# Start-up of a graph layer: diag's loads first, par multiplied into diag on GpSimd, W's loads on ScalarE's queue

**Trace summary.** One profiled execution on the slowest core, in us unless ns is written; L12 is line 12 of the kernel. 1 busy time (PEld: TensorE's weight loads), 2 busy tenths in 40 slices (PEclk: granted clock), 3 DMA queues, 4 the chain that ended last, 5 costly groups with the idle time before them and its releaser, 6 DMA issues.

```text
span 381.9 us, 9917 instructions
## 1 busy us (share of the span) xinstructions
PE 368.6 (97%) x4094; PEld 169.8 (44%) x4094; DVE 276.1 (72%) x270; ACT 214.8 (56%) x423; POOL 159.8 (42%) x165
## 2 busy tenths in 40 slices
PE   5898999999999999999999999999999999999993
PEld 5863555545545453334333433333343333636451
DVE  4898864998676776933993698299549936987536
ACT  4738854957646647208914870694189049663332
POOL 3799823614516426144106413260623246048005
PEclk9899999999999999999999999999999999999997
DMA  7999999999999999993899599959969995930003
GB/s 239 350 350 350 351 349 348 349 349 349 349 348 348 348 348 348 309 313 115 277 347 349 182 351 349 340 190 345 348 218 319 348 348 181 344 111 2 3 2 139
DMA packets 106080, 107.92 MB, mean 283 GB/s; under 512 B 2376, under 2 KB 104776, under 8 KB 106056
## 3 DMA queue, kind: packets, MB, share of 16 engines
q1 hardware_dynamic: 105760, 107.55, 88.0%
q10 hardware_dynamic: 296, 0.02, 0.1%
HBM read 106.25 MB, written 1.31 MB: 282 GB/s over the span
## 4 chain that ended last, share of the span: by engine, by line
PE 93%; DVE 3%; ACT 2%; DMA 1%; ACTq 0%; issue 0%; POOL 0%; POOLq 0%
PE banks L733 37%; PE banks L721 23%; PE banks L703 22%; PE banks L745 9%; PE banks L693 2%; DMA at<-in_L_gnn_diag_i_dram 1%; DVE a_in L635 1%; ACT tT_q L424 1%; DVE var L627 1%; PE banks L810 1%; PE banks L683 0%; DVE at L505 0%; DVE a_in L639 0%; DVE t_rep L567 0%; DVE std L633 0%
## 5 line engine op out<-in xcount | busy, mean ns | idle before, releaser
L547 DVE STREAM_TRANSPOSE at<-a_in 128x1024 f32<-128x1024 f32 x160 | 183.6, 1207 | 30.2 <-issue 23.7
L299 POOL TENSOR_TENSOR moved<-a_in,zero_sb 32x512 f32<-32x512 f32 x120 | 123.6, 1030 | 187.9 <-DMA a_in<-in_adj_dram 180.2
L733 PE MATMUL banks<-at,t_rep 32*64 32x512 f32 x2560 | 140.9, 589 | 1.5 <-DVE t_rep L567 1.5
L412 ACT COPY moved<-a_in 32x512 f32<-32x512 f32 x200 | 123.1, 615 | 13.5 <-DMA a_in<-in_adj_dram 8.7
L733 PEld LDWEIGHTS banks<-at,t_rep 32*64 32x64 f32 x2560 | 55.5, 132 | 84.8 <-issue 82.5
L703 PE MATMUL banks<-a_in,e_sb 128*64 128x256 f32 x800 | 88.6, 380 | 0.2 <-DMA a_in<-in_adj_dram 0.2
L721 PE MATMUL banks<-a_in,e_sb 128*64 128x512 f32 x400 | 86.7, 592 | 0.0
L424 ACT COPY tT_q<-tT_sb 32x256 f32<-32x256 f32 x160 | 64.5, 403 | 21.9 <-DVE tT_sb L560 18.5
L703 PEld LDWEIGHTS banks<-a_in,e_sb 128*64 128x64 f32 x800 | 56.8, 137 | 34.6 <-issue 6.6
L417 ACT COPY tT_hi<-banks 64x256 f32<-64x256 f32 x20 | 7.4, 368 | 105.1 <-PE banks L721 65.7
L721 PEld LDWEIGHTS banks<-a_in,e_sb 128*64 128x64 f32 x400 | 28.7, 137 | 57.3 <-issue 57.3
(11 more groups left out here) (51 smaller groups left out, 93.8 us busy)
## 6 DMA issues: line engine op xcount, KB each, us to landing
a_in<-in_adj_dram SPq DMA_DIRECT2D x100, 1024.0 KB, 10.1
resid<-in_x_dram SPq DMA_DIRECT2D x5, 256.0 KB, 4.6
out_dram<-a_in SPq DMA_DIRECT2D x5, 256.0 KB, 2.1
at<-in_L_gnn_W_u_dram SPq DMA_DIRECT2D x2, 16.0 KB, 3.6
at<-in_L_gnn_W_i_dram SPq DMA_DIRECT2D x2, 16.0 KB, 3.5
at<-in_L_gnn_par_u_dram ACTq DMA_DIRECT2D x1, 0.0 KB
at<-in_L_gnn_par_i_dram ACTq DMA_DIRECT2D x1, 0.0 KB
at<-in_L_gnn_diag_u_dram ACTq DMA_DIRECT2D x1, 8.0 KB, 4.0
```

Source lines behind the costliest of these rows:

```text
L299: gp.tensor_tensor(dst, src, zero, ALU.subtract).then_inc(last_moved[b], 1)
L412: s.copy(dst, src).then_inc(last_moved[b], 1)
L547: v.transpose(dst, src).then_inc(turned[b][g], TURN // 2)
L733: ins = t.matmul(acc[h * D:(h + 1) * D, a, :], t_rep[a * Q:(a + 1) * Q, b, (k - a) % KQ, :], rows, start=(begin and k == 0), stop=(end and ...
```

**Old kernel.**

| what | value |
|---|---|
| median time | 382.24 us |
| profiled execution: its own time / its span | 383.83 us / 381.9 us |
| TensorE matmul busy | 368.6 us (97%) |
| VectorE / ScalarE / GpSimd busy | 276.1 / 214.8 / 159.8 us |
| adjacency loads | 100 of 1,024 KB, 10.1 us from issue to landing |
| TensorE idle before the first turn / before the second turn | 1.50 / 0.79 us, both until GpSimd's multiply by diag |
| granted TensorE clock, 2 to 12 us | 1.00 |
| granted TensorE clock, 12-13, 13-14, 14-15, 15-16, 16-17 us | 0.52, 0.50, 0.50, 0.78, 1.00 |

**Reference program.**

```python
h = maximum(layernorm(x), 0)                       # x: 5120 x 64, float32
u = par_u[0]*par_u[1] * (diag_u[:, None]*h[:2048] @ W_u) + h[:2048]
i = par_i[0]*par_i[1] * (diag_i[:, None]*h[2048:] @ W_i) + h[2048:]
e = concatenate([u, i])
g = adj @ (adj.T @ e)                              # adj: 5120 x 5120, float32
x = x + (g - mean(g)) * rsqrt(var(g) + 1e-5) * gamma + beta + h
```

**Modification.** diag's two loads are queued before par's, and no longer behind the zeroing of `row0`. W's four loads move from SyncE's queue (between x and the adjacency) to ScalarE's, behind gamma and beta. The copy of par out of PSUM goes from VectorE to ScalarE, behind relu and square of chunk 0; the products of par and the scaling of diag go from VectorE to GpSimd. VectorE's five centrings follow one another. The warm-up transposes go from 10, 14, 6 to 14, 10, 8.

```diff
-WARM_UP = (10, 14, 6)
+WARM_UP = (14, 10, 8)
...
@@ sync
-                sp.wait_ge(w2_zeroed, 2)
-                for w2, w in ((w2_u, w_u), (w2_i, w_i)):
-                    sp.dma_start(w2[0:D, 0:D], w).then_inc(w_landed, 16)
-                    sp.dma_start(w2[D:P, D:P], w).then_inc(w_landed, 16)
...
@@ gpsimd
+                pool.wait_ge(par_copied, 1)
+                for j in range(2):
+                    gp.tensor_tensor(par2_sb[:, j:j + 1], par_sb[:, 2 * j:2 * j + 1], par_sb[:, 2 * j + 1:2 * j + 2],
+                                     ALU.mult).then_inc(par2_made, 1)
+                pool.wait_ge(diag_landed, 16 * 2)
+                pool.wait_ge(par2_made, 2)
+                for j, (lo, hi) in enumerate(((0, USER_TILES), (USER_TILES, TILES))):
+                    gp.tensor_tensor(diag_sb[:, lo:hi], diag_sb[:, lo:hi],
+                                     par2_sb[:, j:j + 1].to_broadcast([P, hi - lo]), ALU.mult).then_inc(diag_made, 1)
                 pool.wait_ge(diag_made, 2)
...
@@ scalar
+                act.dma_start(diag_sb[:, 0:USER_TILES], diag_u.rearrange("(p r) -> p r", p=P)).then_inc(diag_landed, 16)
+                act.dma_start(diag_sb[:, USER_TILES:TILES], diag_i.rearrange("(p r) -> p r", p=P))\
+                    .then_inc(diag_landed, 16)
                 act.wait_ge(row0_zeroed, 1)
                 act.dma_start(row0[0:1, 2 * D:2 * D + 2], par_u.unsqueeze(0)).then_inc(par_landed, 16)
                 act.dma_start(row0[0:1, 2 * D + 2:2 * D + 4], par_i.unsqueeze(0)).then_inc(par_landed, 16)
-                act.dma_start(diag_sb[:, 0:USER_TILES], diag_u.rearrange("(p r) -> p r", p=P)).then_inc(diag_landed, 16)
-                act.dma_start(diag_sb[:, USER_TILES:TILES], diag_i.rearrange("(p r) -> p r", p=P))\
-                    .then_inc(diag_landed, 16)
                 act.dma_start(row0[0:1, 0:D], gamma.unsqueeze(0)).then_inc(affine_landed, 16)
                 act.dma_start(row0[0:1, D:2 * D], beta.unsqueeze(0)).then_inc(affine_landed, 16)
+
+                act.wait_ge(w2_zeroed, 2)
+                for w2, w in ((w2_u, w_u), (w2_i, w_i)):
+                    act.dma_start(w2[0:D, 0:D], w).then_inc(w_landed, 16)
+                    act.dma_start(w2[D:P, D:P], w).then_inc(w_landed, 16)
...
+                def copy_par():
+                    act.wait_ge(par_spread, 1)
+                    s.copy(par_sb, acc[:, LAST, 0:4]).then_inc(par_copied, 1)
...
                 for c in range(CHUNKS):
                     relu_x(c)
                     square_x(c)
+                    if c == 0:
+                        copy_par()
...
@@ vector
-                def scale_diag():
-                    dve.wait_ge(diag_landed, 16 * 2)
-                    dve.wait_ge(par_spread, 1)
-                    ordered(v.tensor_copy(par_sb, acc[:, LAST, 0:4]))
-                    for j, (lo, hi) in enumerate(((0, USER_TILES), (USER_TILES, TILES))):
-                        ordered(v.tensor_tensor(par2_sb[:, j:j + 1], par_sb[:, 2 * j:2 * j + 1],
-                                                par_sb[:, 2 * j + 1:2 * j + 2], ALU.mult))
-                        v.tensor_scalar(diag_sb[:, lo:hi], diag_sb[:, lo:hi], par2_sb[:, j:j + 1], None, ALU.mult)\
-                            .then_inc(diag_made, 1)
                 for c in range(CHUNKS):
                     center_x(c)
-                    if c == 1:
-                        scale_diag()
```

More of the change, by code:

```diff
@@ L142, in gnn_kernel @@
         par_spread = sem("par_spread")
+        par_copied = sem("par_copied")
+        par2_made = sem("par2_made")
         affine_spread = sem("affine_spread")
```

**Estimate beforehand.** The prediction took TensorE to bound the kernel, so that only the moment the first strip begins counts. A delay of +0.3 us and a clock gain of -0.9 us gave -0.6 us: 381.6 us, range 380.3 to 383.2.

**After the run.** Slower: a run takes 0.63% more time than it did.

The changed kernel takes 384.76 us (median of 13 runs, 383.21 to 386.32) against 382.36 us of the kernel before (13 runs, 382.10 to 382.96): a ratio of 1.0063, 95% interval 1.0053 to 1.0073. It is slower by 2.4 us, and its runs scatter over 3.1 us where those of before scatter over 0.9. The profiled execution took 384.55 us, with a span of 382.7 us.

What follows compares the result with a forecast made beforehand.

Steps and rivals of the forecast that it cites:

- the clock: TensorE's lower clock from 12 us costs some 1.7 us; a later warm-up end and closer turns win back 0.9 us.
- the delay: Before the first strip, ScalarE's table load and GpSimd's products delay W's first multiply up to 0.4 us; counted +0.3 us.
- worst case: Clock drops just as long, GpSimd's products take twice the estimate, W lands late: first strip 1 us later, 383.2 us.

**Why the prediction was wrong.**

It forecast 381.6 us (380.3 to 383.2), a gain of 0.6 us. Measured were 384.76 us, a loss of 2.4 us. The main cause is that the change put two things in series on ScalarE and GpSimd that had run beside each other: W's four issues in front of ScalarE's table load (5.63 us instead of 3.29), and, behind the first relu and square, the copy of par and four small GpSimd operations. Neither half costs by itself: with W's loads back on SyncE the changed kernel took 382.27 us, with the small operations back on VectorE 381.83, and with W's loads on ScalarE as the only change 382.28, all against 382.31 of the kernel before. Together they start the first turn at 11.16 us instead of 9.56. That costs about 1.0 us as a later start, and about 1.45 us because TensorE sits idle for 3.09 us before it and its clock then falls in 11 of 13 runs, to judge by their mean clock and time.

Two terms of the prediction's sum failed: the clock, put at -0.9 us, had the wrong sign, and the delay, put at +0.3 us, was too small.

**The clock, put at -0.9 us.** The prediction took the drop in the profile of before, which it priced at 1.7 us, as something that every run pays, and gave part of it back. But that execution took 383.83 us where the timed ones have a median of 382.24, and its mean clock of 0.989 stands against 0.994 to 0.998 in 27 runs: there was almost nothing to give back. It also expected the warm-up to end 0.6 us later. It ended at 8.08 us against 8.06. The first warm-up grew by four transposes, but par, now queued behind diag, came 0.9 us later (5.19 against 4.33 us); the second shrank by four, and a wait of 0.30 us for beta went. The two turns did stand closer together, as forecast (1.00 us apart instead of 1.45). But TensorE idled 3.09 us before the first instead of 1.50, and now most runs pay for the clock. With 22 more transposes in that gap, and nothing else changed, the granted clock stayed at 1.00 (2.4 GHz), and the scatter fell from 3.1 to 0.5 us, the median by 1.05 us (384.76 to 383.71). The clock's share is larger than that, as the profiled execution of that kernel also lost 0.5 us to a wait for adjacency at 190.7 us which the changed kernel's profile does not have. The changed kernel's own two runs at a mean clock of 0.997 and 0.998 took 383.21 and 383.37 us, 1.4 to 1.55 us under its median. Whether some of its other runs held such a wait as well, no trace shows. A drop is rarer with a shorter gap, but not excluded: one run in ten had a mean of 0.990, and took 1.4 to 1.6 us more than the median, both with the small operations back on VectorE (383.44 us) and with W's loads moved alone (383.63).

The Trainium skill's page "TensorE: Matmul & The Clock Gate", in its Part 1 on the clock gate, says that the gate has two levels, and that the monitor behind it runs freely and is not reset by the kernel's start, so the same kernel's share of slow matmuls varies from run to run. The runs agree in the variation: one and the same kernel took 383.21 us at a mean clock of 0.997 and 386.32 us at 0.986. That the monitor's phase is the reason no run here shows.

**The delay, put at 0.3 us.** The direction was right, the term too small. The first relu started at 7.03 us, as forecast (7.0). From the end of the copy of par at 8.21 us to the first multiply by diag at 9.71 us GpSimd took 1.5 us for four operations on at most 24 columns, about 0.37 us each with what lies between them; the prediction had 0.15 to 0.25. On VectorE the copy and the same four operations take 0.95 us together; on ScalarE and GpSimd they took 1.64. The multiply began at 9.71 us instead of the forecast 9.2. The first two multiplies by diag then took 2.4 us, where the prediction had a little over 1 us each; in the profile of before they took 2.5. W's first multiply was forecast at 11.9 to 12.3 us and began at 12.66, 0.8 us later than in the profile before. In timed runs, in which the clock of the kernel before holds, the delay is about 1.0 us: the changed kernel's two runs without a drop, to judge by their mean clock, 383.21 and 383.37 us, against 382.31.

**What bounds the kernel.** The prediction said that TensorE never waits long for adjacency, so that only the start of the first strip counts, and adjacency queued earlier gains nothing. For the changed kernel this held: no wait of TensorE for adjacency, and the span ends 348.2 us after the first apply in both profiles. As a general reading it was wrong. With W's loads back on SyncE the first strip began at 16.83 us, TensorE waited 2.7 us for adjacency, and the first apply could not begin before 32.5 us. With the small operations back on VectorE and W's loads left on ScalarE, adjacency was queued 2.5 us earlier; the load that TensorE awaited last came at 29.85 us instead of 30.57, and the first apply began at 31.8. So what the kernel before could have gained from a faster start was about nothing while W stays in front of adjacency: its timed spans of 380.2 to 381.0 us, less 348.2, put its own first apply at 32.0 to 32.8 us (an estimate, as its one profile holds the drop).

**The sum.** Forecast +0.3 - 0.9 = -0.6 us; measured about +1.0 + 1.45 = +2.45 us against the 382.31 us of the kernel before beside these runs. The prediction's worst case, 383.2 us, had named twice the small products' time and a lasting drop, for a start 1 us later, but had no term for a clock that falls more often than before.

**What to carry to other kernels.**

A DMA that moves to an engine's queue costs that engine its issue time (0.53 to 0.62 us for each of W's loads here) ahead of everything behind it in program order; look up what that engine's first real work is, and whether the same change hangs more work behind it. Before an effect seen in one profile is counted as lost time that can be won back, hold the profiled execution's own time against the median of the timed runs: 383.83 against 382.24 us said here that it was not typical. And where a chain is shortened, look for the limit just under it, here the landing of the last adjacency load that TensorE works before the first apply.

**What the runs showed of the hardware.**

Adjacency queued 2.5 us earlier came only 0.7 us sooner (29.85 against 30.57 us). From 9.5 us on the DMA engines moved 343 GB/s or more with W's loads in SyncE's queue and without, so only what moves before counts: between 6 and 8 us it was 162 GB/s with them in front of adjacency and 347 GB/s without. Summed over the stretches from 2 to 9.5 us that is some 0.27 MB more, 0.8 us at 350 GB/s (an estimate).

The Trainium skill's page "DMA: Bandwidth & Descriptors", "Rules for kernel authors", says that spreading DMAs over several issuing engines brings no bandwidth and only saves the sequencer's issue time. The traces agree: the rate from 9.5 us on is the same, and the issue time was worth 0.7 us.

W's small loads took 5.6 to 6.0 us from issue to landing (medians) behind the adjacency stream, from another queue, against 3.5 to 3.6 us in the kernel before, where they were queued ahead of it, and 2.5 to 3.3 us in the changed kernel with them put back there.
